# Second stage of a graph network on one core: the reciprocal, the shift and the normalisation one round later, and three blocks of four on ScalarE

## The chip, the cores and the metric

The kernel runs on one core of one Trainium2 chip. The metric is the time that the device takes for one execution, in microseconds (us). The core has five engines that run their own instruction streams and meet only at semaphores: TensorE (PE), VectorE (DVE), ScalarE (ACT), GpSimd (POOL) and SyncE (SP), whose stream here does nothing but wait and issue DMAs.

## The reference, cut to what matters

50,000 nodes of 128 features each, and 62,500 edges of which 50,000 are the self-loops. The second stage of the kernel is the second graph convolution and the first layernorm (the last three lines):

```
deg_out, deg_in = segment_sum(ones, src), segment_sum(ones, dst)
def conv(h, W, b):
    msgs = (h * rsqrt(max(deg_out, 1))[:, None])[src]
    agg  = segment_sum(msgs, dst)
    return agg * rsqrt(max(deg_in, 1))[:, None] @ W + b
h = relu(conv(x, W1, b1))                  # first stage
h = relu(conv(h, W2, b2))                  # second stage
x = layernorm(x + h)                       # (y - mean) / sqrt(var + eps), row by row
# third stage: edge MLP, segment_sum over dst, node MLP, x = layernorm(x + (x + mesh_new))
```

## The kernel before

The nodes are cut into 98 groups (`G`) of 512 rows. A group lies in SBUF as 128 partitions by 4 blocks (`B`) of 128 features. Three stages run one after the other over all groups; between them every engine waits until the table in memory that the stage before wrote is complete (`tables_complete`). The change touches the second stage, `s == 1`.

Each engine has a Python function (`fast_vector`, `fast_scalar`, `fast_tensor`, `fast_pool`, `fast_sync`) that writes out its stream by the helper `pipeline` (L394). It runs a body once for each round `j`; in the body `at(d)` is group `j + d`. The first and the last rounds are written out, those between are a loop of four rounds a turn. So the order on an engine is fixed by hand, and `at(-1)` or `at(-2)` says how many rounds behind a step runs. Ring buffers have four places (`g.r`) or two (`g.b`).

What each engine does in a round `j` of the second stage:

- TensorE: `stage_b` of group j (L1510, L1512: the 128x128 products into `pB`), then `stage_a` of group j+2: four transposes of its own rows (L1471), and the sums over edges by one-hot matrices (`sums`, L1457), both into `pA`. `stage_a` waits for the one-hot matrix `fhot` of that group and for its loads and gathers.
- ScalarE: four scaled Relu of group j, `pB` to `z` (L1332), the copy of `pA` to `aT` for group j+2 (L1307), then `normalise` of group j-2 (L1295: `y * frs + fnm`, blocks 0 and 1), then `root` of group j-1 (L1301, the square root of the variance, `fsd`).
- VectorE (`second_body`, L1156): half of the one-hot matrix of group j+3 (L1161), the residual add of group j (L1170), the other half (L1161, after which TensorE may start), `invert_root` of group j-1 (L1150, `frs`), four bn_stats of group j (L1178), `invert_mean` of group j-1 (L1154, `fnm`), four bn_aggr of group j (L1186), then the normalisation of blocks 2 and 3 of group j-1 (L1192).
- GpSimd: two indirect DMAs (L913) for each group, which gather 128 rows each, as soon as the sums of the group four before are done.
- SyncE: for round j the load of the rows of group j (L805, `hs_tab`), the small roots (L847), the load of the residual rows of group j-2 (L805, `in_x_dram`), and the store of group j-6 (L862; `lag = 6`), which waits for both engines' part of the normalisation.

In the names of the trace `late` and `early` are large tensors that many buffers share; `fy`, `fx2` lie in `early`, and two places each of the row buffers and of `fo` in `late`, the other two in `gx`, `ga`, `go`.

Of the kernel before, what the change touches and what calls it, by code (L numbers as in the profile page):

```python
# [16 lines left out]
def gnn(nc, x, src, dst, W1, b1, W2, b2, We1, be1, We2, be2, Wn1, bn1, Wn2, bn2, out):  # L17
# [5 lines left out]
    B = 4  # L23
# [7 lines left out]
    with ExitStack() as ctx:  # L31
# [126 lines left out]
        def wait(eng, semaphore, value):  # L158

            if not (isinstance(value, int) and value <= 0):  # L160
                eng.wait_ge(semaphore, value)
# [209 lines left out]
        EDGES = 5  # L371
# [6 lines left out]
        for k in range(DEPTH):  # L378
            at = CLEAN * 2 * D + k * (P + G * B) // 2
# [45 lines left out]
        def after(eng, semaphore, at, back=0):  # L425

            wait(eng, semaphore, at.g + (1 - back))
# [331 lines left out]
        def fast_sync(sp):  # L759
# [12 lines left out]
            for s in range(3):  # L772
# [22 lines left out]
                    sp.wait_ge(pad_stored, 16)  # L795


                lag = 6

                def load(g, rows, table, arrived):  # L800

# [115 lines left out]
        def fast_vector(dve, n):  # L917
# [190 lines left out]
            for s in range(3):  # L1108
# [18 lines left out]
                def linked(g, k, per=per, base=base):  # L1127

                    dve.wait_ge(chain, g.g * per + (base + k))
# [18 lines left out]
                def invert_root(g, ph=ph):  # L1148
                    after(dve, ph.rooted, g)
                    nc.vector.reciprocal(frs[g.r][:, :], fsd[g.r][:, :]).then_inc(ph.recip, 1)  # L1150

                def invert_mean(g, ph=ph):
                    after(dve, ph.recip, g)
                    nc.vector.scalar_tensor_tensor(fnm[g.r][:, :], fmv[g.r][:, :, 0], -1.0, frs[g.r][:, :], ALU.mult, ALU.mult).then_inc(ph.inverted, 1)  # L1154

                def second_body(at, ph=ph, linked=linked):  # L1156

                    ahead, g, behind = at(3), at(0), at(-1)

                    def one_hot(h):  # L1160
                        return nc.vector.tensor_scalar(fhot[ahead.b][:, h, :], iota_b[:, :], dcode[:, h, bass.ds(ahead.g, 1)], None, ALU.is_equal)  # L1161
                    if ahead:
                        after(dve, ph.summed, ahead, 2)
                        one_hot(0)
                    if g:
                        dve.wait_ge(ph.x2_in[g.r], 16 * g.u + 16)
                        after(dve, ph.result, g, 4)
                        after(dve, ph.result_dve, g, 4)
                        after(dve, ph.scaled, g)
                        nc.vector.tensor_tensor(fy[g.r][:, :, :], z[g.b][:, :, :], fx2[g.r][:, :, :], ALU.add).then_inc(chain, 1)  # L1170
                    if ahead:
                        one_hot(1).then_inc(ph.hot_set, 1)
                    if behind:
                        invert_root(behind)
                    if g:
                        linked(g, 1)
                        for i in range(B):
                            last = nc.vector.bn_stats(fst[g.r][:, i, :], fy[g.r][:, i, :])  # L1178
                        last.then_inc(chain, 1)
                    if behind:  # L1180
                        invert_mean(behind)
                    if g:
                        linked(g, 2)
                        dve.sem_inc(held_dve, 1)
                        for i in range(B):
                            last = nc.vector.bn_aggr(fmv[g.r][:, i, :], fst[g.r][:, i, :])  # L1186
                        last.then_inc(ph.posted, 1)
                    if behind:
                        after(dve, ph.inverted, behind)
                        wait(dve, ph.stored[behind.r], 16 * behind.u)  # L1190
                        for i in range(2, B):
                            last = nc.vector.tensor_scalar(fo[behind.r][:, i, :], fy[behind.r][:, i, :], frs[behind.r][:, i:i + 1], fnm[behind.r][:, i:i + 1],  # L1192
                                                           ALU.mult, ALU.add)
                        last.then_inc(ph.result_dve, 1)
# [30 lines left out]
                def body(at, s=s, ph=ph, turn=turn, pick=pick, weigh=weigh):  # L1225
# [20 lines left out]
                    if s == 2 and at(-2):  # L1246
                        invert_root(at(-2))
                        invert_mean(at(-2))
                pipeline(dve, second_body if s == 1 else body, (6, 3, EDGES)[s], (0, 1, 2)[s])
                n[0] += per * G  # L1250

        def fast_scalar(act):
# [33 lines left out]
            for s in range(3):  # L1286
# [4 lines left out]
                def normalise(g, s=s, ph=ph):  # L1291
                    after(act, ph.inverted, g)
                    wait(act, ph.stored[g.r], 16 * g.u)
                    for i in range(2 if s == 1 else B):
                        last = nc.scalar.activation(fo[g.r][:, i, :], fy[g.r][:, i, :], ACT.Identity,  # L1295
                                                    scale=frs[g.r][:, i:i + 1], bias=fnm[g.r][:, i:i + 1])
                    last.then_inc(ph.result, 1)
# [14 lines left out]
                def messages(g, ph=ph):  # L1312
# [7 lines left out]
                    last.then_inc(ph.scaled_msg, 1)  # L1320

                def body(at, s=s, ph=ph, root=root, normalise=normalise, evacuate=evacuate, messages=messages):
                    if s < 2:
                        g = at(0)
                        if g:
                            after(act, ph.mixed, g)
                            if s == 0:
                                wait(act, ph.stored[g.r], 16 * g.u)
                            else:
                                after(act, ph.posted, g, 2)  # L1330
                            for i in range(B):
                                last = nc.scalar.activation((fo[g.r] if s == 0 else z[g.b])[:, i, :], pB[g.b][:, i * D:(i + 1) * D], ACT.Relu,  # L1332
                                                            scale=(nboth if s == 0 else ndst)[:, bass.ds(g.g * B + i, 1)])
                            last.then_inc(ph.result if s == 0 else ph.scaled, 1)
                        if at(2):
                            evacuate(at(2))
                        if s == 0 and at(3):
                            messages(at(3))
                        if s == 0 and at(4):
                            g = at(4)  # L1340
                            after(act, ph.picked, g)
                            after(act, ph.weighed, g, 4)
                            nc.scalar.activation(fc[g.r][:, :], fc[g.r][:, :], ACT.Sqrt, bias=1.0).then_inc(ph.wroot, 1)
                        if s == 1 and at(-2):
                            normalise(at(-2))
                        if s == 1 and at(-1):
                            root(at(-1))
                        return
                    if at(1):
                        evacuate(at(1))  # L1350
                    c = at(EDGES - 1)
                    if c:
                        after(act, ph.parted, c)
                        act.dma_start(msg_tab[bass.ds(c.g * P, P), :], chunk_parts[c.r].rearrange("p k d -> p (k d)")).then_inc(ph.chunk_stored[c.r], 16)
                    c = at(EDGES)
                    if c:
                        after(act, ph.chunk_turned, c)
                        after(act, ph.chunk_mixed, c, 2)
                        nc.scalar.copy(fe[c.b][:, 0:2 * P], pA[1][:, 0:2 * P]).then_inc(ph.chunk_copied, 1)
                    if at(-2):  # L1360
                        root(at(-2))
                    if at(-3):
                        normalise(at(-3))
                    if c:
                        after(act, ph.chunk_mixed, c)
                        after(act, ph.parted, c, 2)
                        wait(act, ph.chunk_stored[c.r], 16 * c.u)
                        nc.scalar.activation(fm[c.b][:, 0, :], pB[1][:, 0:D], ACT.Relu)
                        nc.scalar.activation(chunk_parts[c.r][:, 0, :], pB[1][:, 0:D], ACT.Relu).then_inc(ph.msgs, 1)
                    g = at(1)  # L1370
                    if g:
                        after(act, ph.mixed, g)
                        after(act, ph.radd, g, 2)
                        nc.scalar.activation(fs[g.b][:, :], pB[0][:, :], ACT.Relu, bias=be1c[:, 0:1]).then_inc(ph.scaled, 1)
                    g = at(0)
                    if g:
                        after(act, ph.hid, g)
                        after(act, ph.outp, g, 2)
                        nc.scalar.activation(mT[g.b][:, :], pC[1][:, :], ACT.Relu, bias=bn1c[:, 0:1]).then_inc(ph.hidact, 1)  # L1379

                pipeline(act, body, (4, 2, EDGES)[s], (0, 2, 3)[s])

        def fast_tensor(pe):
            for k, of in enumerate((start_row, count_row)):
# [350 lines left out]
```

## Time and profile before

| | us |
|---|---|
| median of 3 runs | 1382.77 |
| lowest, highest | 1380.09, 1384.97 |
| the profiled execution, its whole time | 1380.44 |
| its span in the profile | 1378.5 |

| engine | busy us in the span | share |
|---|---|---|
| TensorE matmul | 1174.5 | 85% |
| VectorE | 1129.4 | 82% |
| ScalarE | 949.1 | 69% |
| GpSimd | 658.1 | 48% |

The shares are averages over three stages with different limits. The second stage begins to gather at 453 us and its last store lands at about 787 us; its steady part is from 470 to 780 us. A row of the timeline gives start, length, engine, line, operation, output and input; what stands in brackets at its end is how long the engine had been idle and what ended that. Lengths of neighbours on one engine overlap a little, so the pace of an engine is read from the distance between starts.

### The profile page before, as it was taken

The page shows a single profiled execution, that of the slowest core. Times are in us where ns is not written, and L with a number is a line of the kernel's source. Part 1 is how long each engine was busy: PE and PEld are TensorE (multiplying, and loading weights), DVE is VectorE, ACT ScalarE, POOL GpSimd, SP SyncE. Part 2 cuts the span into 40 slices and gives each one's busy share as a digit, 9 for nine tenths or more (in the row PEclk, how much of TensorE's full clock was granted, in tenths as well). Part 3 has the DMA queues.
Part 4 walks back from the last instruction along what each step waited for, and adds up shares of the span by engine and source line. Part 5 has one row for each costly group of instructions (what it writes and reads, how often), then busy time and mean ns, then how long its engine had stood idle before and what let it go on. Part 6 is the DMA issues. An engine that isn't in the chain of part 4 may idle for free.

```text
span 1378.5 us, 37186 instructions
## 1 busy us (share of the span) xinstructions
PE 1174.5 (85%) x7085; PEld 874.6 (63%) x7207; DVE 1129.4 (82%) x4520; ACT 949.1 (69%) x2684; POOL 658.1 (48%) x627
## 2 busy tenths in 40 slices
PE   1175999999999677777787479999999999999996
PEld 1151778887778566666666456666666666666663
DVE  6899888888887699999999738787878787877786
ACT  4202677777777577787877637777777777777776
POOL 3082777777600677776777253333333333333310
PEclk9987999999999899999999869999999999999998
DMA  1012577777766688888888635555555555555543
GB/s 38 6 31 54 168 212 213 212 215 215 212 182 190 186 272 260 265 263 265 263 266 261 194 98 159 169 166 168 165 169 166 166 166 166 166 166 168 164 154 113
DMA packets 190951, 245.79 MB, mean 178 GB/s; under 512 B 44075, under 2 KB 96705, under 8 KB 190904
## 3 DMA queue, kind: packets, MB, share of 16 engines
q1 hardware_dynamic: 155576, 209.31, 49.2%
q0 software_dynamic: 18816, 25.76, 7.3%
q10 hardware_dynamic: 16512, 10.23, 2.3%
q14 instruction: 35, 0.29, 0.1%
q8 instruction: 12, 0.20, 0.1%
HBM read 170.22 MB, written 87.77 MB: 187 GB/s over the span
## 4 chain that ended last, share of the span: by engine, by line
PE 67%; DVE 19%; issue 6%; ACT 4%; DMA 2%; DVEq 0%; ACTq 0%; SPq 0%; another core or an unknown queue 0%; POOL 0%; POOLq 0%
PE pA L1457 9%; PE pD L1545 6%; PE pB L1517 6%; PE pB L1512 6%; PE pC L1553 6%; PE pC L1555 6%; PE pA L1471 5%; PE pC L1457 5%; PE pA L1478 3%; DVE fst L1178 3%; DVE early L1170 2%; DVE fhot L1161 2%; PE pA L1485 2%; PE pB L1493 2%; PE pB L1494 2%
## 5 line engine op out<-in xcount | busy, mean ns | idle before, releaser
L913 POOL DMA_INDIRECT early<-in_x_dram,sidx x196 | 224.0, 1143 | 125.0 <-issue 92.8
L1512 PEld LDWEIGHTS pB<-w,aT 128*128 128x128 f32 x1568 | 205.9, 192 | 23.3
L1512 PE MATMUL pB<-w,aT 128*128 128x128 f32 x1568 | 206.6, 275 | 3.8
L1307 ACT COPY aT<-pA 128x512 f32<-128x512 f32 x196 | 114.9, 586 | 88.6 <-PE pA L1457 84.4
L913 POOL DMA_INDIRECT ga<-hs_tab,sidx x100 | 115.6, 1156 | 123.7 <-DMA hs_tab<-go 78.9
L913 POOL DMA_INDIRECT ga<-x_tab,dense_src x50 | 49.9, 998 | 177.5 <-issue 155.4
L913 POOL DMA_INDIRECT late<-hs_tab,sidx x96 | 112.0, 1166 | 40.4 <-issue 40.4
L1238 DVE TENSOR_TENSOR aT<-pC,early 128x512 f32<-128x512 f32 x98 | 67.8, 692 | 74.9 <-PE pC L1457 74.9
L1379 ACT ACTIVATE mT<-pC,bn1c 128x512 f32<-128x512 f32 x98 | 67.4, 688 | 87.5 <-PE pC L1557 44.0
L1295 ACT ACTIVATE go<-early,fnm,frs 128x128 f32<-128x128 f32 x300 | 125.6, 484 | 1.9 <-DVE fnm L1154 1.9
L1295 ACT ACTIVATE late<-early,fnm,frs 128x128 f32<-128x128 f32 x288 | 120.7, 484 | 0.7 <-DVE fnm L1154 0.6
L913 POOL DMA_INDIRECT late<-x_tab,dense_src x48 | 47.9, 998 | 145.1 <-issue 145.1
L1332 ACT ACTIVATE z<-pB,ndst 128x128 f32<-128x128 f32 x392 | 110.3, 362 | 1.4 <-PE pB L1512 1.4
L1545 PE MATMUL pD<-wn,mT 128*128 128x128 f32 x784 | 103.7, 275 | 0.9 <-ACT mT L1379 0.8
L1517 PE MATMUL pB<-xT,wes 128*128 128x512 f32 x196 | 101.7, 601 | 0.7 <-ACT xT L1310 0.7
L1553 PE MATMUL pC<-xT,wn1a 128*128 128x512 f32 x196 | 100.3, 593 | 0.0
L1555 PE MATMUL pC<-aT,wf 128*128 128x512 f32 x196 | 100.1, 592 | 0.0
L1545 PEld LDWEIGHTS pD<-wn,mT 128*128 128x128 f32 x784 | 95.2, 192 | 3.0 <-ACT mT L1379 1.9
L1457 PE MATMUL pC<-early 128*128 128x256 bf16 x588 | 80.8, 274 | 10.1 <-issue 9.7
L1141 DVE BATCH_NORM_STATS2 fst<-early 128x6 f32<-128x128 f32 x392 | 85.5, 281 | 3.3
L1178 DVE BATCH_NORM_STATS2 fst<-early 128x6 f32<-128x128 f32 x392 | 84.5, 278 | 0.0
L1332 ACT ACTIVATE go<-pB,deg_out 128x128 f32<-128x128 f32 x200 | 57.1, 369 | 34.6 <-PE pB L1512 33.9
(289 smaller groups left out, 3000.7 us busy)
## 6 DMA issues: line engine op xcount, KB each, us to landing
early<-in_x_dram SPq DMA_DIRECT2D x97, 256.0 KB
early<-msg_tab SPq DMA_DIRECT2D x196, 96.0 KB, 1.9
hs_tab<-go SPq DMA_DIRECT2D x50, 256.0 KB
gx<-hs_tab SPq DMA_DIRECT2D x50, 256.0 KB
x_tab<-go SPq DMA_DIRECT2D x50, 256.0 KB, 3.1
gx<-x_tab SPq DMA_DIRECT2D x50, 256.0 KB
gx<-in_x_dram SPq DMA_DIRECT2D x49, 256.0 KB
out_dram<-go SPq DMA_DIRECT2D x49, 256.0 KB, 2.6
```

The source lines that it names most:

```text
L913: nc.gpsimd.indirect_dma_start(out=dest, out_offset=None, in_=(x, hs_tab, x1_tab)[s][:, :], in_offset=bass.IndirectOffsetOnAxis(ap=index, ...
L1141: last = nc.vector.bn_stats(fst[g.r][:, i, :], fy[g.r][:, i, :])
L1178: last = nc.vector.bn_stats(fst[g.r][:, i, :], fy[g.r][:, i, :])
L1295: last = nc.scalar.activation(fo[g.r][:, i, :], fy[g.r][:, i, :], ACT.Identity, scale=frs[g.r][:, i:i + 1], bias=fnm[g.r][:, i:i + 1])
L1307: nc.scalar.copy(aT[g.b][:, :], pA[g.b][:, :]).then_inc(ph.evacuated, 1)
L1332: last = nc.scalar.activation((fo[g.r] if s == 0 else z[g.b])[:, i, :], pB[g.b][:, i * D:(i + 1) * D], ACT.Relu, scale=(nboth if s == 0 el ...
L1457: last = nc.tensor.matmul(halves(dest, h), rows[:, h, :], ones_of[:, h, :].rearrange("p (i q) -> p i q", i=B), start=first and h == 0, sto ...
L1512: last = nc.tensor.matmul(pB[g.b][:, i * P:(i + 1) * P], aT[g.b][:, i * P:(i + 1) * P], (w1 if s == 0 else w2)[:, :], start=False, stop=i ...
L1517: nc.tensor.matmul(pB[0][:, :], wes[:, :], xT[g.b][:, :], start=True, stop=True).then_inc(ph.mixed, 1)
L1545: last = nc.tensor.matmul(pD[g.b][:, i * P:(i + 1) * P], mT[g.b][:, i * P:(i + 1) * P], wn2[:, :], start=True, stop=True)
L1553: nc.tensor.matmul(pC[1][:, :], wn1a[:, :], xT[g.b][:, :], start=True, stop=False)
L1555: nc.tensor.matmul(pC[1][:, :], wf[:, :], aT[g.b][:, :], start=False, stop=False)
```

## The change

In the second stage VectorE's `behind` becomes group j-2 instead of j-1, so the reciprocal (L1150), the shift (L1154) and VectorE's part of the normalisation (L1192) run one round later than before. ScalarE's `normalise` goes from group j-2 to group j-3, while `root` stays at group j-1. VectorE normalises block 3 alone, ScalarE blocks 0 to 2. The store runs 7 rounds behind instead of 6. The two pipelines get one more round at their end.

```diff
@@ fast_sync
-                lag = 6
+                lag = 7 if s == 1 else 6
@@ second_body (VectorE)
-                    ahead, g, behind = at(3), at(0), at(-1)
+                    ahead, g, behind = at(3), at(0), at(-2)
...
-                        for i in range(2, B):
+                        for i in range(3, B):
...
-                pipeline(dve, second_body if s == 1 else body, (6, 3, EDGES)[s], (0, 1, 2)[s])
+                pipeline(dve, second_body if s == 1 else body, (6, 3, EDGES)[s], (0, 2, 2)[s])
@@ fast_scalar
-                    for i in range(2 if s == 1 else B):
+                    for i in range(3 if s == 1 else B):
...
-                        if s == 1 and at(-2):
-                            normalise(at(-2))
+                        if s == 1 and at(-3):
+                            normalise(at(-3))
...
-                pipeline(act, body, (4, 2, EDGES)[s], (0, 2, 3)[s])
+                pipeline(act, body, (4, 2, EDGES)[s], (0, 3, 3)[s])
```

VectorE in a round of the second stage's loop, before. The numbers are those of the ring buffers: the round's own group is 2 (`fst2`), the one behind is 1 (`frs1`, `fnm1`); `fhot` and `late` with `iota_b` are the one-hot matrix ahead.

```order
L1170 TENSOR_TENSOR early<-z0,early 128x512
L1161 ISA
L1161 TENSOR_SCALAR late<-iota_b,dcode 128x256
L1150 RECIPROCAL frs1<-fsd1 128x4
L1129 ISA
L1178 BN_STATS fst2<-early 128x6 x4
L1154 SCALAR_TENSOR_TENSOR fnm1<-fmv1,frs1 128x4
L1129 REGISTER_ALU
L1186 BN_AGGR fmv2<-fst2 128x2 x4
L1192 TENSOR_SCALAR go1<-early,frs1,fnm1 128x128 x2
```

The same round of VectorE with the change:

```order
L1170 TENSOR_TENSOR early<-z0,early 128x512
L1161 ISA
L1161 TENSOR_SCALAR late<-iota_b,dcode 128x256
L1150 RECIPROCAL frs0<-fsd0 128x4
L1129 ISA
L1178 BN_STATS fst2<-early 128x6 x4
L1154 SCALAR_TENSOR_TENSOR fnm0<-fmv0,frs0 128x4
L1129 REGISTER_ALU
L1186 BN_AGGR fmv2<-fst2 128x2 x4
L1192 TENSOR_SCALAR go0<-early,frs0,fnm0 128x128
```

The places in the round are the same; the three steps behind now belong to group 0 instead of group 1, and one block is normalised instead of two.

ScalarE from a copy to the next round's first Relu, before (`fsd0` is the square root for ring place 0, one group behind; `frs3` belongs to the group two behind):

```order
L1307 COPY aT1<-pA1 128x512
L1295 ACTIVATE late<-early,fnm3,frs3 128x128 x2
L1301 ACTIVATE fsd0<-fmv0,eps 128x4
L1332 ISA
L1332 ACTIVATE z0<-pB0,ndst 128x128
```

The same place of ScalarE with the change:

```order
L1307 COPY aT1<-pA1 128x512
L1295 ACTIVATE late<-early,fnm2,frs2 128x128 x3
L1301 ACTIVATE fsd0<-fmv0,eps 128x4
L1332 ISA
L1332 ACTIVATE z0<-pB0,ndst 128x128
```

The root stays with ring place 0 in both; the normalisation ahead of it is of ring place 2 instead of 3, and has three blocks.

## Rows read from the trace of the kernel before

**Rows 1.** Windows: engine busy (instructions), granted clock, DMA share, GB/s; two stretches

```profile
470.00:780.00 310.00, 244.31 (x1562) 209.39 (x1606) 287.08 (x1425) 245.44 (x763) 214.42 (x184) 1.00 0.84 260
485.00:490.00 5.00, 3.69 (x26) 3.16 (x26) 4.43 (x23) 4.59 (x16) 4.08 (x4) 1.00 0.93 312
```

**Rows 2.** Waits, 470 to 780: who waited for whom, us in total, times, longest

```profile
ACT aT L1307 <- PE pA L1457: 63.9, 92, 1.2
...
PE pA L1471 <- DVE fhot L1161: 47.4, 46, 1.2
...
DVE frs L1150 <- ACT fsd L1301: 12.6, 41, 0.5
```

**Rows 3.** Chain that ended last, in order of time, 560 to 760 and 601 to 608

```profile
602.72 0.67 ACT go L1295 x2
...
607.20 0.63 PE pA L1471 x4
...
746.71 0.67 ACT go L1295 x2
```

**Rows 4.** Timeline, 600 to 622, VectorE

```profile
602.19 0.34 DVE L1161 TENSOR_SCALAR late<-iota_b,dcode 128x256 f32<-128x256 bf16 x1
...
603.82 0.18 DVE L1150 RECIPROCAL frs<-fsd 128x4 f32<-128x4 f32 x1 [0.43 <-ACT fsd L1301]
...
605.26 0.57 DVE L1192 TENSOR_SCALAR go<-early,frs,fnm 128x128 f32<-128x128 f32 x2
...
605.75 0.35 DVE L1161 TENSOR_SCALAR fhot<-iota_b,dcode 128x256 f32<-128x256 bf16 x1
...
608.83 0.35 DVE L1161 TENSOR_SCALAR late<-iota_b,dcode 128x256 f32<-128x256 bf16 x1
```

**Rows 5.** Timeline, ScalarE, 607 to 612, then the first stage, 300 to 312

```profile
608.73 0.59 ACT L1307 COPY aT<-pA 128x512 f32<-128x512 f32 x1 [1.14 <-PE pA L1457]
...
609.21 0.88 ACT L1295 ACTIVATE late<-early,fnm,frs 128x128 f32<-128x128 f32 x2
...
610.18 1.12 ACT L1332 ACTIVATE z<-pB,ndst 128x128 f32<-128x128 f32 x4
...
303.39 1.14 ACT L1332 ACTIVATE late<-pB,deg_out 128x128 f32<-128x128 f32 x4 [0.60 <-PE pB L1512]
304.59 0.59 ACT L1307 COPY aT<-pA 128x512 f32<-128x512 f32 x1
...
309.81 1.14 ACT L1332 ACTIVATE go<-pB,deg_out 128x128 f32<-128x128 f32 x4 [0.68 <-PE pB L1512]
310.93 0.59 ACT L1307 COPY aT<-pA 128x512 f32<-128x512 f32 x1
```

**Rows 6.** Page, costliest groups: busy us, mean ns of one, idle before

```profile
L1295 ACT ACTIVATE late<-early,fnm,frs 128x128 f32<-128x128 f32 x288 | 120.7, 484 | 0.7 <-DVE fnm L1154 0.6
```

**Rows 7.** Timeline, GpSimd's gathers and VectorE's residual add, 605 and 487

```profile
605.84 1.73 POOL L913 DMA_INDIRECT ga<-hs_tab,sidx  x1 [0.47 <-issue]
...
606.01 0.68 DVE L1170 TENSOR_TENSOR early<-z,early 128x512 f32<-128x512 f32 x1
...
487.76 1.00 POOL L913 DMA_INDIRECT ga<-hs_tab,sidx  x1 [0.30 <-issue]
...
488.21 0.68 DVE L1170 TENSOR_TENSOR early<-z,early 128x512 f32<-128x512 f32 x1
```

**Rows 8.** Timeline, SyncE and TensorE, 610 to 617; then the stores L862, issue to landing

```profile
610.97 0.33 SPq L805 DMA_DIRECT2D gx<-hs_tab  x1
...
616.53 0.42 PEld L1471 LDWEIGHTS pA<-ident,gx 128*128 128x128 f32 x4 [0.30 <-DVE late L1161]
...
DMA to landing us min/median/max: 2.6/3.2/3.9
```

**Rows 9.** Timeline, the end of the second stage on ScalarE, 770 to 830

```profile
783.54 0.28 ACT L1301 ACTIVATE fsd<-fmv,eps 128x4 f32<-128x4 f32 x1
...
784.26 0.88 ACT L1295 ACTIVATE go<-early,fnm,frs 128x128 f32<-128x128 f32 x2 [0.44 <-DVE fnm L1154]
```

## The prediction

> **What bounds the kernel now.** I read the windows first, then the waits, then the chain of waits, and last the timeline of single rounds. The change touches the second stage alone, so the question is what sets the pace there. [rows 1] gives it for 470 to 780 us: of 310 us VectorE is busy 287, 93%; TensorE and ScalarE are at 79% each, GpSimd at 69%, the DMA engines at 0.84, and TensorE's granted clock is 1.00, its upper level of 2.4 GHz. The share of VectorE alone suggests that it is the bound, but a full engine that also waits belongs to a loop, and the waits show one [rows 2]: ScalarE's copy waits for TensorE's sums in 92 rounds (63.9 us), TensorE's transposes wait for VectorE's one-hot matrix (47.4 us in 46 rounds of one parity), and VectorE's reciprocal waits for ScalarE's square root, 12.6 us in 41 rounds. The chain runs through just these [rows 3]: ScalarE's normalisation at 602.72, its square root, VectorE's reciprocal at 603.82 [rows 4], then everything that stands behind the reciprocal in VectorE's order until the one-hot matrix of the next round, TensorE at 607.20, ScalarE's copy at 608.73 and its normalisation at 609.21 [rows 5]. From 602.72 to 609.21 is 6.49 us, and that is two rounds.
>
> The pace: the same step of the chain stands at 602.72 and at 746.71 [rows 3], 143.99 us and 44 rounds later (eleven turns of the loop of four), so 3.27 us a round; that is 0.03 over 6.49 / 2, which I put down to the loop's branch. That the waiting round of VectorE takes 605.75 - 602.19 = 3.56 and the next 608.83 - 605.75 = 3.08 [rows 4] says the same (mean 3.32 for this pair): in one of two rounds VectorE stands 0.43 us for the root. Between 470 and 780 us lie some 92 such rounds, the count of the copy's waits in [rows 2].
>
> **Edit 1, the steps behind run one round later.** The reciprocal in round j now needs the root of group j-2, which ScalarE has issued a whole round before. The wait of 0.43 us in every other round goes, and with it the loop: its work, 6.49 us plus the third block below, now spreads over three rounds instead of two, some 2.3 us each. It costs nothing on VectorE: the same instructions stand in the same places. The residual add writes a buffer of four places that `normalise` of group j-4 must have left; that now comes from ScalarE's round j-1 instead of j-2, but the add waits for the Relu of ScalarE's round j anyway, which stands behind it in the same stream. ScalarE's part of group j-3 needs the shift that VectorE made in its round j-1; it lies more than a microsecond ahead of the copy and is hidden. The store goes one round further back together with its source, so in SyncE's stream it still waits for what ScalarE does right behind the copy of the same round; nothing queued behind it (the loads of L805, L847) moves, but for the 0.4 us of edit 2.
>
> **Edit 2, a block moves from VectorE to ScalarE.** On VectorE two blocks take 605.75 - 605.26 = 0.49 us from start to the next instruction [rows 4], so one block is worth 0.25. The round without a wait was 3.08; it becomes 2.83. On ScalarE two blocks last 0.88 us [rows 5] and one alone 0.484 [rows 6], since neighbours overlap a little, so a third adds 0.40.
>
> **What is late next.** ScalarE. Its round has four pieces: from the copy to the normalisation 609.21 - 608.73 = 0.48; normalisation and root until the first Relu 610.18 - 609.21 = 0.97; the third block 0.40 [rows 5, 6]; and from the first Relu to the copy. That last piece is always stretched by a wait for TensorE in this stage, so I bound it from the first stage, where the same pair runs with no wait: 310.93 - 309.81 = 1.12 and 304.59 - 303.39 = 1.20 [rows 5]; the first is the floor, the second what more of the rounds there show, and I take 1.17. The sum is 0.48 + 0.97 + 0.40 + 1.17 = 3.02, and 0.03 for the loop's branch: 3.05 us a round, between 3.00 and 3.08 by the two bounds, and 3.15 if the copy has another 0.07 to wait in each round. A loop of two rounds also goes through ScalarE: Relu, residual add, one-hot matrix, TensorE, copy, normalisation, root, Relu. From the residual add at 606.01 to the copy at 608.73 are 2.72 us with no other wait in it [rows 5, 7]; with the Relu before it (1.12 and about 0.1 to wake VectorE), 0.48, 0.97 and 0.40 it is 5.79, 2.90 a round, just below ScalarE's own floor. VectorE (2.83) and TensorE (79% of 3.27 is 2.6) lie lower still. So ScalarE ends up nearly full, which its 79% of today does not suggest.
>
> The sum: 92 rounds x (3.27 - 3.05) = 20 us less. At the end of the stage something comes back. Today the last normalisation starts 784.26 - 783.54 = 0.72 us after the last root [rows 9]. With the change the last root stands behind three blocks (0.40 later), then the normalisation of group 96 runs (0.19 for the root's place and 0.88 + 0.40 - 0.10 = 1.18), and only then that of group 97, itself 0.40 longer: 0.40 + (1.37 - 0.72) + 0.40 = 1.4 us. Net 19 us off the profiled execution's own 1380.4, which gives 1361. That execution lies 2.3 us under the median of the runs shown, whose spread is 5 us; I put the median after at 1363.
>
> **Transfers.** The stage moves 260 GB/s at a DMA share of 0.84 now; at 3.05 us a round it would be 279 GB/s at 0.90. The stretch from 485 to 490 us ran 312 GB/s at 0.93 [rows 1], so the rate exists. The rows of a group are asked for at 610.97 and used at 616.53 [rows 8], 5.56 us later; that the landing fits is seen from the wait being for VectorE. Three rounds of 3.05 instead of 3.27 and the store 0.40 later leave 5.56 - 0.66 - 0.40 = 4.5 us. Loads have no landing time in the trace; stores of the same size take 2.6 to 3.9, median 3.2 [rows 8]. It should fit, with little over a microsecond to spare.
>
> **Rivals.** (1) ScalarE is quicker than I take it, and the loop of 2.90 with the branch decides, 2.93 a round: 92 x 0.34 - 1.4 = 30 us less, 1350. For it: lengths in a stream without waits may overlap more. Against it: 1.12 is the smallest distance shown.
>
> (2) Part of the gain goes into loads that land late. The round is then (4.17 + landing) / 3, where 4.17 is the way from TensorE's start at 607.20 [rows 3] to the load at 610.97 and the 0.40: a landing of 5.3 us gives 3.16, 92 x 0.11 - 1.4 = 9 us less, 1371. For it: the share of 0.90. Against: the store's 3.9 at most.
>
> (3) No change, by GpSimd. A gather takes 1.00 us and a pause of 0.30 when nothing disturbs it, as at 487.76, so a pair takes 2.60; but the one at 605.84 took 1.73, and VectorE's residual add, 0.68 us long, had begun 0.17 us into it [rows 7]. If each pair meets one add in full, it takes 2.60 + 0.68 = 3.28 us, the round of today; the time is then 1381 to 1384. Against it: the gather at 487.76, with an add that began 0.45 us into it, took 1.00, so only an add that covers the gather's first quarter of a microsecond costs anything, and a GpSimd that falls behind moves away from it. The mean of 214.42 us over 184 gathers [rows 1] is 1.17, thus 2.93 a pair with the pauses of 0.30, under 3.05. The Trainium skill, SBUF — State Buffer, section Who interferes with whom, says that a VectorE instruction with two inputs in SBUF contends with a GpSimd instruction that reads SBUF, and that the other one then blocks for the whole instruction; by that rule each add costs a gather its full 0.68 us and the change gives nothing. The gather at 605.84 agrees with it, the one at 487.76 does not.
>
> (4) Slower. The loads again, with the price above: from a landing of 5.64 us on, (4.17 + 5.64) / 3 passes 3.27, and each further microsecond costs 0.33 us a round, 31 us in all. At 6 us it is 3.39 a round, 92 x 0.12 + 1.4 = 12 us more, 1393. It needs queues much longer than the 3.9 us of the slowest store. With the milder form of (3), pairs at the worst gather seen (1.73: 3.33 a pair), it is 7 us more.
>
> **Chances.** ScalarE as the bound, 1356 to 1371: 0.57. Rival 1: 0.10. Rival 2: 0.15. Rival 3: 0.11. Rival 4: 0.07. A measurement of this kernel tells about 0.3%, 4 us, from no change. Faster by more than that: 0.57 + 0.10 + 0.15 = 0.82; within: 0.11; slower: 0.07. The range that should hold the time 8 times in 10 is 1351 to 1378: it leaves out rivals 3 and 4, and of rival 1 its far end.
>
> **What would show it.** Right: the reciprocal's wait for the root gone; the distance between two residual adds 3.0 to 3.1 us; ScalarE over 93% busy between 470 us and the end of the stage, its copy's wait for TensorE down from 63.9 us to under 20; VectorE with waits of its own at the residual add or the one-hot matrix; one block of L1192 for each group; a DMA share near 0.90. Wrong: TensorE waiting for DMAs (rivals 2 and 4), GpSimd's gathers with no pause but 0.30 and a mean over 1.3 us (rival 3), or a round still at 3.27 with a new wait in the loop. If the third block costs more than 0.40, the round grows by as much.

## The result and the profile after

| | before | changed |
|---|---|---|
| median, us | 1382.51 (4 runs) | 1359.97 (4 runs) |
| lowest, highest | 1380.09, 1384.97 | 1358.31, 1361.03 |
| span of the profiled execution | 1378.5 | 1359.0 |
| first gather of the second stage to first gather of the third | 453.16 to 788.10, 334.9 | 456.29 to 769.75, 313.5 |

The ratio is 0.9836, with a 95% interval from 0.9814 to 0.9857: 22.5 us less. In the two profiles the second stage is 21.5 us shorter. It begins 3.1 us later, and what follows it is 1.2 us shorter; over the profiles of all kernels here its first gather lies between 453.2 and 456.3 us, and the rest behind it takes 588.5 to 590.4. Forecast were 1363 us and a range from 1351 to 1378.

The windows of the changed kernel, with the columns of [rows 1] (TensorE, weight loads, VectorE, ScalarE, GpSimd, granted clock, DMA share, GB/s):

```profile
470.00:755.00 285.00, 243.13 (x1563) 209.78 (x1608) 262.16 (x1318) 272.49 (x842) 194.19 (x186) 1.00 0.89 281
...
548.00:554.00 6.00, 3.55 (x23) 3.08 (x25) 4.89 (x25) 3.88 (x13) 2.73 (x3) 1.00 0.97 308
```

ScalarE is busy for 272.5 of 285 us, 96%, VectorE 92%. The waits of the same stretch up to 760 us, which answer to [rows 2]:

```profile
PE pA L1471 <- DVE fhot L1161: 22.4, 40, 0.7
...
ACT aT L1307 <- PE pA L1457: 9.8, 26, 2.0
DVE early L1170 <- ACT z L1332: 9.2, 23, 2.0
...
PE pA L1471 <- issue: 7.0, 4, 2.3
...
DVE early L1170 <- DMA early<-in_x_dram: 2.2, 3, 1.0
PE pA L1471 <- DMA gx<-hs_tab: 1.0, 2, 0.5
```

The reciprocal's wait for the square root is no longer among them, and the copy's wait fell from 63.9 to 9.8 us. New are two: VectorE's residual add waits for ScalarE's Relu, and TensorE waits at its transposes four times for something that the profile does not name, and twice for a load. One turn of the loop of four rounds on the timeline, the first Relu of each round, and one copy:

```profile
599.97 1.12 ACT L1332 ACTIVATE z<-pB,ndst 128x128 f32<-128x128 f32 x4
...
600.97 0.59 ACT L1307 COPY aT<-pA 128x512 f32<-128x512 f32 x1
...
602.79 1.14 ACT L1332 ACTIVATE z<-pB,ndst 128x128 f32<-128x128 f32 x4
...
605.78 1.12 ACT L1332 ACTIVATE z<-pB,ndst 128x128 f32<-128x128 f32 x4
...
611.89 1.11 ACT L1332 ACTIVATE z<-pB,ndst 128x128 f32<-128x128 f32 x4
```

611.89 - 599.97 = 11.92 us for four rounds, 2.98 a round where it was 3.27 [rows 3]. Most turns of the stage take this long. What stands between two of them is the loop through the residual add:

```profile
601.22 0.69 DVE L1170 TENSOR_TENSOR early<-z,early 128x512 f32<-128x512 f32 x1 [0.23 <-ACT z L1332]
...
602.42 0.63 PE L1471 MATMUL pA<-ident,late 128*128 128x128 f32 x4 [0.53 <-DVE fhot L1161]
...
603.95 0.58 ACT L1307 COPY aT<-pA 128x512 f32<-128x512 f32 x1
...
604.43 1.26 ACT L1295 ACTIVATE go<-early,fnm,frs 128x128 f32<-128x128 f32 x3
```

Relu at 599.97, the add that waited for it, the one-hot matrix, TensorE that waited for that, the copy, three blocks and the root, Relu at 605.78: 5.81 us for two rounds. In the next two rounds VectorE's own work stands in the way as well, and they take 6.11. VectorE waits for the Relu once in a turn, 0.23 us at 601.22; its other three adds start with no wait.

At the longest of the four waits the rows that TensorE uses at 552.10 had been asked for at 545.57, 6.5 us before; the residual rows of 552.55, for whose load the profile says that VectorE waited, had been asked for at 546.83, 5.7 us before:

```profile
545.57 0.33 SPq L805 DMA_DIRECT2D gx<-hs_tab  x1
...
546.83 0.33 SPq L805 DMA_DIRECT2D early<-in_x_dram  x1
...
552.10 0.63 PE L1471 MATMUL pA<-ident,gx 128*128 128x128 f32 x4 [2.35 <-issue]
...
552.55 0.69 DVE L1170 TENSOR_TENSOR early<-z,early 128x512 f32<-128x512 f32 x1 [1.02 <-DMA early<-in_x_dram]
```

So these waits are taken for late loads as well, though the profile does not name them. The four turns that hold them take 12.6 to 13.5 us instead of 11.9, 4.9 us in all.

### The profile page after: what moved, and what is told of

Its sections match the earlier page's. It is cut to its first block, busy times and chain, and to the rows that moved or that the text cites. A ratio compares the mean times of both kernels' runs of the same rounds, so it can differ in the third digit from the quotient of the medians.

```text
span 1359.0 us, 37255 instructions
## 1 busy us (share of the span) xinstructions
PE 1173.9 (86%) x7085; PEld 875.1 (64%) x7207; DVE 1107.6 (81%) x4422; ACT 981.7 (72%) x2782; POOL 632.1 (47%) x627
## 4 chain that ended last, share of the span: by engine, by line
PE 65%; DVE 16%; issue 8%; ACT 4%; DMA 4%; SPq 1%; DVEq 1%; ACTq 0%; another core or an unknown queue 0%; POOL 0%; POOLq 0%
PE pA L1457 8%; PE pD L1545 6%; PE pB L1517 6%; PE pC L1553 6%; PE pC L1555 6%; PE pB L1512 6%; PE pC L1457 5%; PE pA L1471 5%; PE pA L1478 3%; PE pA L1485 2%; PE pB L1493 2%; DVE fst L1178 2%; PE pB L1494 2%; DMA t<-srow_tab 2%; ACT z L1332 2%
## 5 line engine op out<-in xcount | busy, mean ns | idle before, releaser
L913 POOL DMA_INDIRECT early<-in_x_dram,sidx x196 | 220.9, 1127 | 125.0 <-issue 92.2
L913 POOL DMA_INDIRECT ga<-hs_tab,sidx x100 | 104.2, 1042 | 132.9 <-DMA hs_tab<-go 84.9
L1295 ACT ACTIVATE go<-early,fnm,frs 128x128 f32<-128x128 f32 x350 | 145.2, 488 | 0.0
L1295 ACT ACTIVATE late<-early,fnm,frs 128x128 f32<-128x128 f32 x336 | 139.3, 486 | 0.5 <-DVE fnm L1154 0.5
L913 POOL DMA_INDIRECT late<-hs_tab,sidx x96 | 100.6, 1048 | 38.1 <-issue 38.1
```

The source lines that it names most:

```text
L913: nc.gpsimd.indirect_dma_start(out=dest, out_offset=None, in_=(x, hs_tab, x1_tab)[s][:, :], in_offset=bass.IndirectOffsetOnAxis(ap=index, ...
```

## The experiments

The theory under test: the loop of two rounds through the square root set the pace before; moving the steps by a round breaks it; the third block trades VectorE's time for ScalarE's, whose own work is then the bound (the forecast) or, against that, a second loop (rival 1). Each set of kernels was measured beside the kernel before on one chip, so the ratios compare, and times only within one set.

**Only the round moved.**

```diff
 # on the changed kernel: two blocks on each engine again
-                        for i in range(3, B):
+                        for i in range(2, B):
-                    for i in range(3 if s == 1 else B):
+                    for i in range(2 if s == 1 else B):
```

> Only the round is moved: reciprocal, shift and normalisation run one round later, but each engine keeps two blocks. If the loop through the square root set the pace and VectorE's own work comes next, a round takes about 3.08 to 3.11 us (before 3.27): 14 to 17 us less than before, 1366 to 1369, and the reciprocal's wait for the root is gone. If instead the block taken from VectorE is what brings the gain, this kernel gains under 5 us.

Measured: 1359.52 us against 1379.67, ratio 0.9853 (0.9835 to 0.9872), 20 us less. The waits for the root are gone, and VectorE hardly stops; here are a window of this kernel (columns as above) and two residual adds four rounds apart:

```profile
620.00:650.00 30.00, 25.69 (x168) 21.82 (x168) 29.02 (x150) 25.31 (x81) 21.63 (x20) 1.00 0.89 282
```

```profile
640.65 0.68 DVE L1170 TENSOR_TENSOR early<-z,early 128x512 f32<-128x512 f32 x1
...
652.95 0.68 DVE L1170 TENSOR_TENSOR early<-z,early 128x512 f32<-128x512 f32 x1
```

12.30 / 4 = 3.08 us a round, as most turns of this kernel take (a few take 12.17, and the expectations below use 3.04, read from one of those), VectorE 29.0 of 30 us busy. The move alone brings most of the gain. The round came out as expected; the time fell by 20 us, 3 more than the 14 to 17 that were worked out from it. TensorE waits for no load here.

**Only the split changed.**

```diff
 # on the kernel before
-                        for i in range(2, B):
+                        for i in range(3, B):
-                    for i in range(2 if s == 1 else B):
+                    for i in range(3 if s == 1 else B):
```

> Only the split is changed: ScalarE normalises three blocks, VectorE one, in the old rounds. If the loop of two rounds sets the pace, it grows by 0.40 on ScalarE and loses 0.25 on VectorE, 6.64 us for two rounds, 3.35 a round: about 7 us more than before, 1390. If VectorE's work of 93% busy was the bound, it gets 0.25 x 92 = 23 us less, 1360.

Measured: 1387.45 against 1379.67, ratio 1.0062 (1.0045 to 1.0079), 8 us more. The wait in the loop grew from 12.6 to 34.4 us between 470 and 780:

```profile
DVE frs L1150 <- ACT fsd L1301: 34.4, 66, 1.0
...
620.27 1.12 ACT L1332 ACTIVATE z<-pB,ndst 128x128 f32<-128x128 f32 x4
...
633.61 0.60 ACT L1332 ACTIVATE z<-pB,ndst 128x128 f32<-128x128 f32 x2
```

Four rounds take 13.34 us, 3.34 each; 3.35 was expected. A quarter of a microsecond less on an engine that was 93% busy, and 0.40 more on ScalarE, which was 79% busy, brought a loss, because both stand in the loop. With the run before, that settles what bounded the kernel before.

**One block left out.** Block 2 of each group is normalised by nobody in the second stage.

```diff
 # on the changed kernel
-                    for i in range(3 if s == 1 else B):
+                    for i in range(2 if s == 1 else B):
```

> The changed kernel with block 2 of each group of the second stage not normalised by anyone (that quarter of the table is left as it was): ScalarE has two blocks, VectorE one. If ScalarE's own work sets the round of 2.98 us, the bound goes to VectorE's 2.83 to 2.85 and 9 to 12 us are gained on the changed kernel, 1348 to 1351. If late loads already set the pace of the changed kernel, the time stays within 3 us of 1360, and TensorE's waits grow.

Measured: 1345.76 against 1379.67, ratio 0.9758 (0.9741 to 0.9774). By the ratios that is 11 us under the changed kernel, for the 0.40 us of work taken from each round of ScalarE. Two adds four rounds apart:

```profile
641.23 0.76 DVE L1170 TENSOR_TENSOR early<-z,early 128x512 f32<-128x512 f32 x1
...
652.82 0.69 DVE L1170 TENSOR_TENSOR early<-z,early 128x512 f32<-128x512 f32 x1
```

11.59 / 4 = 2.90 us a round, 0.08 less than the changed kernel's 2.98, and late loads are nearly gone (1.2 us of TensorE's waits). VectorE, 28.6 of 30 us busy between 620 and 650, stops it there: apart from a pause of 0.20 us once in a turn it waits for nobody. So its own round with one block is 2.90 and not the 2.83 to 2.85 that were expected. This run does not tell ScalarE's own work from the loop, since the block is in both.

**All four blocks on ScalarE.**

```diff
 # on the changed kernel; VectorE's part and the waits for it (result_dve) go
-                    for i in range(3 if s == 1 else B):
+                    for i in range(B):
```

> The changed kernel with all four blocks on ScalarE and none on VectorE. If ScalarE's work is the bound, the round grows by the price of a block, 0.40, to about 3.38 us: 36 us over the changed kernel, 1395 to 1398, slower than before by over 10 us. If the two-round loop or the loads are the bound, less than half of that.

Measured: 1378.31 against 1379.67, ratio 0.9993 (0.998 to 1.0006): as fast as before, not 15 us slower. By the ratios it is 22 us over the changed kernel, which is neither the 36 of a changed kernel bound by ScalarE nor under half of it. Here ScalarE never stops: a window of this kernel, and its timeline (the lines are lower by 8, L1324 is the Relu and L1299 the copy):

```profile
620.00:650.00 30.00, 24.43 (x162) 20.68 (x160) 23.39 (x120) 30.00 (x94) 20.51 (x19) 1.00 0.85 262
```

```profile
622.16 1.26 ACT L1324 ACTIVATE z<-pB,ndst 128x128 f32<-128x128 f32 x4
623.16 0.74 ACT L1299 COPY aT<-pA 128x512 f32<-128x512 f32 x1
...
631.79 1.29 ACT L1324 ACTIVATE z<-pB,ndst 128x128 f32<-128x128 f32 x4
```

The two Relu at 622.16 and 631.79 are three rounds apart: a full ScalarE needs 9.63 / 3 = 3.21 us for a round with four blocks, so 3.21 - 0.39 = 2.82 for three. From the first Relu to the copy it takes 1.00 us, not the 1.17 of the forecast. The changed kernel shows the same in the rounds in which the copy has nothing to wait for: 1.00 from the Relu at 599.97 to the copy at 600.97, and 2.82 to the next Relu. The changed kernel's 2.98 a round lies above that, so ScalarE's own work was not its bound, although it was 96% busy. With four blocks it is, and the 22 us are the distance: (3.21 - 2.98) x 92 = 21.

**The store one round further back, the one-hot matrix first, and both,** beside the changed kernel itself on one chip.

```diff
 # store at 8 rounds
-                lag = 7 if s == 1 else 6
+                lag = 8 if s == 1 else 6
 # one-hot first
                         one_hot(0)
+                        one_hot(1).then_inc(ph.hot_set, 1)
...
-                    if ahead:
-                        one_hot(1).then_inc(ph.hot_set, 1)
                     if behind:
                         invert_root(behind)
```

> The changed kernel itself, beside the next three on one chip: about 20 to 23 us under the kernel before, with a round of 2.98 us and some stalls of about 2 us for loads that land late.

> The changed kernel with the store one more round back in SyncE's stream (8 instead of 7), so that the loads queued behind it no longer wait for ScalarE's normalisation and go out about a round earlier. If late loads cost the changed kernel its four stalls (7 us of TensorE's waits), those go and it gains 4 to 7 us. If the stalls come from the DMA engines being full (0.94 to 0.97 in those stretches) whatever the order, nothing changes (within 2 us).

> The changed kernel with both halves of the one-hot matrix ahead of the residual add on VectorE, so that TensorE may start 0.60 us earlier in the round; the work of every engine is the same. If the loop of two rounds (Relu, add, one-hot, TensorE, copy, normalisation, root, Relu: 5.81 us) holds the round at 2.98, the round falls to the 2.86 us that the kernel with one block left out shows, 9 to 12 us less than the changed kernel. If ScalarE's own work is the bound, nothing changes (within 2 us).

> Both edits: the store at 8 rounds and the one-hot matrix ahead of the add. If loop and late loads are separate costs, the gains add up: 13 to 18 us under the changed kernel. If the DMA engines are the next bound, the sum is less than the larger of the two plus 2 us.

| kernel | median us | ratio to before (1381.61), 95% |
|---|---|---|
| changed kernel again | 1360.21 | 0.9845 (0.9819 to 0.9871) |
| store at 8 rounds | 1356.70 | 0.9817 (0.9804 to 0.9830) |
| one-hot first | 1351.22 | 0.9780 (0.9767 to 0.9794) |
| both | 1349.52 | 0.9766 (0.9753 to 0.9779) |

The one-hot matrix ahead of the add changes no engine's work and gains 9.0 us; its interval and the changed kernel's do not meet. So the order of the loop did hold the round. The pace alone does not give all of it: a turn without late loads takes 11.71 us, 2.93 a round and not the 2.86 expected, and 0.05 us over 92 rounds are 5 us; the rest is that its late loads lengthened the turns less than in the changed kernel's profile of this set. Between two late loads ScalarE's rounds are down to its own 2.82 (here L1331 is the Relu, L1470 the transposes):

```profile
601.75 1.14 ACT L1331 ACTIVATE z<-pB,ndst 128x128 f32<-128x128 f32 x4
...
604.57 1.17 ACT L1331 ACTIVATE z<-pB,ndst 128x128 f32<-128x128 f32 x4
...
607.39 1.19 ACT L1331 ACTIVATE z<-pB,ndst 128x128 f32<-128x128 f32 x4
607.55 0.63 PE L1470 MATMUL pA<-ident,late 128*128 128x128 f32 x4 [1.29 <-DMA late<-hs_tab]
```

and TensorE waits for loads in 25 places, 24 us in all, of which only some 4 us lengthen turns, by the distances of the adds. Its waits from 470 to 740 us:

```profile
PE pA L1470 <- DMA late<-hs_tab: 15.2, 15, 1.7
...
PE pA L1470 <- DMA gx<-hs_tab: 8.7, 10, 1.8
```

With the store at 8 rounds and nothing else the wait for an unnamed cause, 8.6 us in 6 places in the changed kernel's profile of this set, is gone, and no wait of TensorE for a load of rows is left, although the DMA share is higher (0.92 against 0.88 from 470 to 740 us). So, as far as one profile of each kernel shows, it was the order in SyncE's stream and not full DMA engines that made them late. In the trace the stage went from 316.6 to 308.7 us; in the medians the gain is 3.5 us and the two intervals overlap in part, so its size is only roughly known. In the changed kernel's profile of this set, and in that of the next, the granted clock also fell behind such a stall, here after a wait of TensorE of 2.19 us that ended at 551.73; four matmuls of the sums then took 1.91 us instead of 1.03. In the first profile of the changed kernel the clock stayed at 1.00.

```profile
553.00:555.00 2.00, 2.00 (x7) 1.46 (x6) 1.83 (x13) 0.59 (x2) 0.00 (x0) 0.50 0.99 320
```

The 0.50 is the lower of the two levels, 1.2 GHz. So a part of what the store's place brought in the trace is the clock.

Both edits together come to 1349.5, 10.7 us under the changed kernel: more than the larger part by 1.7, less than the sum of 12.5 and than the 13 to 18 expected. The profile lists no wait of TensorE for a load of rows there, so it is not the DMA engines that stop it. A turn takes 11.70 us, and three of its four rounds 2.86:

```profile
619.54 0.68 DVE L1171 TENSOR_TENSOR early<-z,early 128x512 f32<-128x512 f32 x1
...
622.40 0.67 DVE L1171 TENSOR_TENSOR early<-z,early 128x512 f32<-128x512 f32 x1
622.70 1.25 POOL L913 DMA_INDIRECT late<-hs_tab,sidx  x1 [0.30 <-issue]
...
624.25 1.00 POOL L913 DMA_INDIRECT late<-hs_tab,sidx  x1 [0.30 <-issue]
...
625.26 0.67 DVE L1171 TENSOR_TENSOR early<-z,early 128x512 f32<-128x512 f32 x1
...
630.67 0.64 DVE L1161 TENSOR_SCALAR late<-iota_b,dcode 128x256 f32<-128x256 bf16 x2 [0.20 <-issue]
631.24 0.68 DVE L1171 TENSOR_TENSOR early<-z,early 128x512 f32<-128x512 f32 x1
```

VectorE waits for no other engine in this turn and pauses 0.20 us once. GpSimd's pauses are 0.30 each, and one of them ends with TensorE's sums. A pair of gathers takes 1.25 + 0.30 + 1.00 + 0.30 = 2.85 us, the distance of the adds, but a gather is as long as its place beside the add makes it, so GpSimd can follow the pace of the adds. Who waits for whom from 470 to 740 us speaks for VectorE as the bound:

```profile
PE pA L1470 <- DVE fhot L1161: 19.9, 42, 0.6
...
PE pA L1470 <- DMA ga<-hs_tab,sidx: 2.1, 3, 1.3
...
DVE early L1171 <- ACT z L1331: 0.7, 1, 0.7
```

TensorE waits for VectorE's one-hot matrices in 42 rounds and for gathers in 3, and VectorE waits for another engine once. No run of its own tested it.

**What the split is worth,** on one chip with the changed kernel.

> The changed kernel once more, beside the next two on one chip: 20 to 23 us under the kernel before.

> Only the round moved, two blocks on each engine, beside the changed kernel on one chip. Its round was 3.04 us against 2.98, so without anything else the changed kernel should be 0.06 x 92 - 0.8 = 5 us faster. If the stalls for late loads, which only the changed kernel showed, eat that, the two lie within 3 us of each other.

> Only the round moved, and the store at 8 rounds. Two blocks on each engine showed no wait of TensorE for a load, so if the order in SyncE's stream only matters where loads land late, nothing changes against the same kernel with the store at 7 (within 2 us), and the 4 us between this and the three-block kernel with 8 rounds is what the split itself is worth. If it gains as much as the changed kernel did (3 to 4 us), the order of stores is worth something by itself.

| kernel | median us | ratio to before (1380.60), 95% |
|---|---|---|
| changed kernel | 1356.80 | 0.9841 (0.9807 to 0.9875) |
| round moved alone | 1361.12 | 0.9864 (0.9850 to 0.9879) |
| round moved alone, store at 8 | 1360.16 | 0.9850 (0.9837 to 0.9863) |

With the store at 7 the split shows 4.3 us in the medians, but the intervals overlap, and the changed kernel's runs reached from 1354 to 1370 where the other's stayed within 3 us: its late loads vary from run to run. With the store at 8 the ratios are 0.9850 and, in the set before, 0.9817: 0.0033 of 1381 is 4.6 us. The rounds give more, 12.30 against 11.92 us in a turn, 0.095 x 92 - 0.8 = 7.9 (0.8 is the third block in each of the last two normalisations), and the stages of the two profiles differ by 316.36 - 308.74 = 7.62. So the split is worth 5 to 8 us; the 0.06 a round of the expectation came from the short turn. The kernel without late loads gains 1 us from the store's place, within noise. So the store matters only where loads are late.

## Why the prediction held where it did, and the step that failed

**The bound before** was read rightly, as a loop and not as a full engine. Moving the steps alone gave 20 us, and taking 0.25 us off the 93% busy VectorE while giving 0.40 to ScalarE in the same loop cost 8.

**Edit 1.** The wait for the root went. The loads kept the time that was forecast for them: rows asked for at 604.04 are used at 608.53, 4.49 us later, where the forecast had 4.5.

**Edit 2.** VectorE's block and ScalarE's were priced at 0.25 and 0.40. ScalarE's is borne out: 3.21 a round for four blocks, and three blocks 1.26 to 1.28 us long against 0.88 for two. VectorE's came out lower: 3.08 with two blocks and 2.90 with one, 0.18. In one round of each turn taking the block away gains almost nothing (3.17 us with two, 3.14 with one), because a pause of 0.20 us appears. So VectorE's floor is 2.90 and not 2.83.

**What is late next: this step failed.** The forecast took ScalarE's own work as the new bound, 0.48 + 0.97 + 0.40 + 1.17 + 0.03 = 3.05. The mis-sized term is the last piece, from the first Relu to the copy, which was bounded from the first stage at 1.12 to 1.20. It is 1.00, and ScalarE's floor with three blocks is 2.82. The reading that failed: 1.12 was called a floor because the profile shows no wait before the copy. There was one, hidden under the last Relu. The sums that the copy needs ended just before it in both rounds of [rows 5], at 303.52 + 1.03 = 304.55 for the copy at 304.59, and at 310.90 for the one at 310.93:

```profile
309.81 1.14 ACT L1332 ACTIVATE go<-pB,deg_out 128x128 f32<-128x128 f32 x4 [0.68 <-PE pB L1512]
309.87 1.03 PE L1457 MATMUL pA<-fhot,fm 128*128 128x256 f32 x4
...
310.93 0.59 ACT L1307 COPY aT<-pA 128x512 f32<-128x512 f32 x1
```

In the changed kernel too, wherever this distance is over 1.03, the copy starts 0.03 to 0.04 us behind the sums; for the copy at 600.97, 1.00 behind its Relu, they had ended at 600.79.

What the runs show in place of ScalarE as the bound is two things at once. VectorE's own stream takes 11.6 to 11.7 us for four rounds, and the loop of rival 1, through Relu, add, one-hot matrix, TensorE and copy, puts the rest on it, up to 11.92. The loop was worked out at 5.79 us for two rounds and measured at 5.81 in one pair and, with VectorE in its way, 6.11 in the next, 2.98 a round instead of 2.93. That the loop costs something was shown by the one-hot matrix set first; that VectorE is the floor under it rests on its waits in two kernels. The sign "over 93% busy" was met with 96%, and still ScalarE was not the bound.

**Transfers and rival 2.** The share of 0.90 was forecast and 0.89 measured. The margin of a microsecond was not enough everywhere: a load took 5.7 us and, if the unnamed wait is one, another over 6, where the stores' slowest took 3.9 [rows 8], and TensorE stalled four times, 7 us in all. So part of rival 2 came with rival 1: 92 x (3.27 - 2.98) = 26.7, less 1.4 at the end, is 25 us; 21.5 were measured in the stage, and the turns with late loads, 4.9 us too long in all, more than cover the rest. That the total lay near the forecast is luck: the round was 0.07 us shorter than forecast, 6 us in all, and the late loads, which the sum put at nothing, took most of that back. The rivals' times of 1350 and 1371 leave out the 2 us from the profiled execution to the median that the forecast's own 1363 has.

**The end of the stage** was put at 1.4 us more. The last add now starts at 761.35 and the last normalisation ends at 766.80:

```profile
761.35 0.69 DVE L1170 TENSOR_TENSOR early<-z,early 128x512 f32<-128x512 f32 x1
...
764.21 0.28 ACT L1301 ACTIVATE fsd<-fmv,eps 128x4 f32<-128x4 f32 x1
764.40 2.40 ACT L1295 ACTIVATE go<-early,fnm,frs 128x128 f32<-128x128 f32 x6
```

That is 5.45 us; before it was 785.14 [rows 9] less 781.06, where that kernel's last add began, 4.08. The difference is 1.37.

**Rival 3.** Its extreme, a full 0.68 us for every add, did not come: the mean of a gather fell from 1.17 to 1.04 us. The prediction read the rule of the Trainium skill (SBUF — State Buffer, Who interferes with whom), that a VectorE instruction with two inputs in SBUF contends with a GpSimd instruction that reads SBUF, as a charge of the add's full length on every gather. The traces agree that an add lengthens a gather, but by an amount that hangs on when the add begins: in the fastest complete kernel 1.25 us with an add that began 0.30 us earlier, in most rounds, and nothing with one that begins at its end. In the changed kernel most adds begin well before a gather or near its end, and the longest gather takes 1.50.

## What to carry to other kernels

Before taking work off the busiest engine, look whether it waits at all: if it waits in a loop for an engine that waits for it, move the step that closes the loop a round later, which costs no work. After that, the order within a round may be worth as much as the balance: here a 0.35 us instruction set ahead of a 0.69 us one gained 9 us with no engine's work changed, and the split between engines 5 to 8. Bound an engine's own floor from a stretch in which it never waits, and where only a pair of instructions is at hand, look when the input of the second was ready: a wait that ends while the first still runs is not listed. Read the pace from several turns of the loop, since single ones differ. Leave loads more time than the slowest store of the same size took, and do not let a store that waits for an engine stand ahead of them in the same stream.

## What the runs showed of the hardware that was not expected

Four Relu and the copy behind them take 1.00 us from start to start when the copy's input is ready; the 1.12 to 1.20 of other rounds held a wait that the profile does not list. At a DMA share of 0.97 over 6 us a load of 256 KB that VectorE waited for landed 5.7 us after it was issued, while at a share of 0.84 none of the stores of that size took over 3.9. A gather's issue on GpSimd takes 1.00 us, and an add of VectorE lengthens it if it begins between half a microsecond before the gather and a quarter behind its start: 1.25 us with an add 0.30 us earlier, 1.73 with one 0.17 us into it, 1.00 with one 0.45 us into it. A few gathers of 1.12 to 1.16 stand behind adds that had just ended, so the edge is not sharp. VectorE pauses once in each turn of four rounds, 0.20 us when it normalises one block and 0.3 when it normalises none, and not when it normalises two; no run shows why. A stall of TensorE of 2.19 us was followed by a granted clock of 0.50 from 553 to 555 us in one profile of the changed kernel, one of 2.35 by no fall in another.
